# Second and third feed-forward: expert outputs drained by ScalarE and summed by GpSimd instead of VectorE

## The chip, the cores and the metric

The kernel runs on one core of one Trainium2 chip. The metric is the device time of one execution in microseconds (us). A core has TensorE (PE, matrix products into eight PSUM banks), VectorE (DVE), ScalarE (ACT), GpSimd (POOL) and a DMA queue engine (SP). Each engine works through its own list of instructions in order, and semaphores tie the lists together.

## The reference

Four pairs of gated layers update a residual `x` of 4 x 256 tokens by 128 features. The second and the third feed-forward are mixtures of experts, and the change lies in them:

```python
x = x + tanh(g_ffn[1]) * _L1_ffn_ref(_layernorm(x), ...)   # here "ffn1": 6 routed experts and a shared one
x = x + tanh(g_ffn[2]) * _L2_ffn_ref(_layernorm(x), ...)   # here "ffn2": 8 routed experts
# each: hidden = silu(x w1_e) * (x w3_e);  y_e = hidden w2_e
#       out = sum over e of weight[token, e] * y_e   (two experts per token have a weight that is not zero)
```

Around them stand the attentions: att1 (before ffn1), att2 (an mLSTM, before ffn2) and att3 (a retention, before the last feed-forward, a stack of four mixtures called moe0 to moe3).

## The kernel before

The tokens are two halves of 512 (`hf` 0 and 1), each four tiles (`T`) of 128 tokens. Everything is float32 and computed densely: every expert runs on all tokens and its output is weighted, with zero where it was not chosen. The halves are independent up to the end, so that the feed-forward of one half runs beside the attention of the other. One hand-written string, `ORDER`, lists the steps; every engine walks through the same string and issues its share of each step, so the string sets the order on each engine.

In ffn1 and ffn2 a step `u<k>` is one chunk of a first layer: PE makes the gate and the up product (128x512 each), ScalarE takes the gate out of its bank with Silu into `gated` (the helper `drain`, L711), VectorE multiplies it with the up product into `hidden` (L1795). ffn1 has one chunk per expert, ffn2 two. A step `y<e>` is the second layer of expert `e`: PE fills the one bank of ring "o" (two banks in the first half of ffn1) with `y_e`; then VectorE takes it out, in four instructions of 128x128 that multiply each token tile by its weight and add it to `acc` in SBUF (L1808 for the first expert, L1810 for the others; the shared expert of ffn1 is a plain copy, L1803). PE may refill the bank once `out_drained` says that it was read. The step `last` adds `acc` times the layer's gate to the residual (L1422), and `n0` to `n3` are the pieces of the next layer norm, with a reciprocal square root on GpSimd (L608).

What stands between: beside ffn1 of half 0 the steps `x<d>` and `s<d>` of att1 of half 1, where GpSimd multiplies shifted tokens (L657, four buffers) and VectorE reduces them (L1439); beside ffn1 of half 1 the steps `rows<h>` of att2, where ScalarE takes exponentials (L835) and VectorE multiplies with them (`sc`, L1838); beside ffn2 of half 1 the retention, whose normalisation `rn0` to `rn7` (L1543 to L1569) ends just ahead of `y7`. A part of the string:

```
u1 y0 u2 y1 u3 y2 att1.1: x5 s2 ffn1.0: u4 att1.1: x6 s3 x7 s4 x8 s5 x9 s6 x10 s7 ffn1.0: y3 u5 att1.1: x11 s8 x12
s9 ffn1.0: y4 u6 y5 att1.1: x13 s10 x14 ffn1.0: y6 last att1.1: s11 x15 s12 s13 s14 s15 scores soft v0 v1 ffn1.0: n0
```

Of the kernel before, what the change touches and what calls it, by code (L numbers as in the profile page):

```python
# [39 lines left out]
ALU = mybir.AluOpType  # L40
# [3 lines left out]
P = 128  # L44
# [264 lines left out]
def build(nc, x_in, ctx_in, ctxT_in, small_in, w0_in, w1_in, w2_in, w3_in, b2_in, out):  # L309
    with ExitStack() as stack:  # L310
# [3 lines left out]
        def sem(name):  # L314
            return stack.enter_context(nc.semaphore(name))
# [81 lines left out]
        def spare(at, *shape):  # L397

            return cut(arena, 2 * NW3 + at, *shape)
# [31 lines left out]
        own = scr(4608, T, D)  # L431
        prod1 = [spare(2048 + 512 * s, T, D) for s in range(3)] + sprod
        acc = spare(3584, T, D)

        grow = scratch[0:64, 0:S]
        row = [scratch[0:NB * MH, 512 * (1 + s):512 * (1 + s) + S] for s in range(4)]
# [49 lines left out]
        score_filled, score_drained = sem("score_filled"), sem("score_drained")  # L486
        turned_filled, turned_drained = sem("turned_filled"), sem("turned_drained")
        out_filled, out_drained = sem("out_filled"), sem("out_drained")
        negmax_ready = sem("negmax_ready")
        masked_ready = sem("masked_ready")  # L490
        logits_ready = sem("logits_ready")
# [101 lines left out]
        def _(pool):  # L593
# [49 lines left out]
            for part, name, hf in steps:  # L643
# [18 lines left out]
                    rsqrt(T)  # L662
                if part == "tail" and name != "moe3" and (name, hf) != ("ffn1", 1):
                    rsqrt(T)
                if part == "bias":
                    l = int(name[3])
                    if (l, hf) == (0, 0):
                        pool.wait_ge(b2_loaded, 16)
                    C = combs[hf][:, 0:T * E3].rearrange("p (t e) -> p t e", t=T)

                    def weighted_bias(dst, e):
                        return pool.tensor_tensor(dst, C[:, :, e].unsqueeze(2).broadcast_to([P, T, D]),
                                                  b2all[:, l, e, :].unsqueeze(1).broadcast_to([P, T, D]), ALU.mult)
# [25 lines left out]
        def _(act):  # L699
# [30 lines left out]
            for part, name, hf in steps:  # L730
# [80 lines left out]
                    drain(at[("a", "gate") + divmod(k, C)], gated[:, k % 2, :], ACT.Silu)  # L811
                if (part, name) == ("t2", "ffn2"):
                    weights(name)

                if name == "att2" and part == "flog":

# [495 lines left out]
        def _(dve):  # L1312
# [67 lines left out]
            def top2_of_sigmoids(comb, E, piece):  # L1380

                if piece < 2:
                    beaten(comb, E, piece)
                    return
                C = comb[:, 0:T * E].rearrange("p (t e) -> p t e", t=T)
                dve.wait_ge(weights_ready, seen(weights_ready))
                settle(dve.scalar_tensor_tensor(comb[:, 0:T * E], comb[:, 0:T * E], 1.5, pr[:, 0:T * E], ALU.is_lt, ALU.mult))
                settle(dve.tensor_reduce(rs4[:, 0:T], C, AX, ALU.add))
                settle(dve.tensor_scalar(rs4[:, 0:T], rs4[:, 0:T], 1e-8, None, ALU.add))
                settle(dve.reciprocal(rs4[:, T:2 * T], rs4[:, 0:T]))  # L1390
                settle(dve.tensor_tensor(C, C, bc(rs4[:, T:2 * T], [P, T, E], 2), ALU.mult))

            def top2_of_softmax(comb, E, piece=-1):

# [250 lines left out]
            for part, name, hf in steps:  # L1645
# [123 lines left out]
                if name == "ffn2" and part in ("t0", "t1", "t2"):  # L1769
                    top2_of_softmax(comb, R, int(part[1]))  # L1770
                if name == "ffn2" and part == "t3":
                    settle(softmax_weights(comb, R))
# [15 lines left out]
                if name in ("ffn1", "ffn2") and part[0] == "u":  # L1788
# [4 lines left out]

                    dve.wait_ge(act_drained, g.drained)
                    dve.tensor_tensor(hidden[:, e % 2, c, :], b_, gated[:, k % 2, :], ALU.mult).then_inc(dve_drained, 1)  # L1795
                if name in ("ffn1", "ffn2") and part[0] == "y":
                    e = int(part[1:])
                    turn = at["o", "y", e]
                    dve.wait_ge(out_filled, turn.filled)
                    y = BANK[turn.bank].rearrange("p (t d) -> p t d", t=T)  # L1800
                    g = e if name == "ffn2" else FFN1_ORDER[e]
                    if g == E1 and name == "ffn1":
                        last = dve.tensor_copy(acc, y)  # L1803
                    else:
                        for t in range(T):
                            w = comb[:, t * R + g:t * R + g + 1]
                            if e == 0:
                                last = dve.tensor_scalar(acc[:, t, :], y[:, t, :], w, None, ALU.mult)  # L1808
                            else:
# [270 lines left out]
```

## Time and profile before

| | |
|---|---|
| time, median of 3 runs (lowest, highest) | 769.5 us (769.01, 771.26) |
| the profiled execution's own time | 769.91 us |
| its span, first to last instruction | 768.1 us |
| PE busy | 659.0 us (86%) |
| VectorE busy | 472.3 us (61%) |
| ScalarE busy | 289.7 us (38%) |
| GpSimd busy | 133.5 us (17%) |
| granted TensorE clock, mean | 0.918 |

The busy times are sums over the whole span. The stages have different limits, so what a change in one of them is worth is read from the rows of that stage, and all times in the rows count from the start of the span.

### The profile page before, as it was taken

To read this page: it belongs to the slowest core of one execution; us is meant where nothing else is said; L and a number is where in the kernel's file an instruction comes from. 1 tells how busy PE (TensorE), PEld (TensorE's weight loads), DVE (VectorE), ACT (ScalarE), POOL (GpSimd) and SP (SyncE) were. 2 spreads that over 40 slices of the span, in tenths; PEclk is the share of its full clock that TensorE was granted. 3 is DMA by queue.
4 is the path that set the end of the run, shared out by engine and by line. 5 is a ranking of instruction groups with operands and counts; after the bars stand their busy time and mean duration, and the time that the engine had idled before them with its cause. 6 is when DMAs were issued, how large, how long until landed. Compare 5 with 4: busy or idle time off the path is not lost.

```text
span 768.1 us, 11965 instructions
## 1 busy us (share of the span) xinstructions
PE 659.0 (86%) x4634; PEld 465.6 (61%) x4634; DVE 472.3 (61%) x1372; ACT 289.7 (38%) x531; POOL 133.5 (17%) x145
## 2 busy tenths in 40 slices
PE   4489999899694799599999955996699999999997
PEld 2487767476452556356657643675387767767776
DVE  5467778428689566657786577536862584674732
ACT  2247767425021235342223321732423344343431
POOL 5200001005042200201000001400332042241510
PEclk9659999999987889899999986898779999999999
DMA  4730003220000000400101003200000200200000
GB/s 132 165 77 2 1 2 155 93 127 1 0 1 0 1 0 1 165 0 1 29 15 41 1 1 82 57 1 1 1 0 2 110 1 1 110 1 1 2 15 14
DMA packets 12008, 27.07 MB, mean 35 GB/s; under 512 B 816, under 2 KB 10288, under 8 KB 10800
## 3 DMA queue, kind: packets, MB, share of 16 engines
q1 hardware_dynamic: 11808, 26.17, 10.8%
q8 instruction: 37, 0.61, 0.3%
q10 hardware_dynamic: 144, 0.13, 0.1%
q14 instruction: 19, 0.16, 0.1%
HBM read 19.38 MB, written 0.52 MB: 26 GB/s over the span
## 4 chain that ended last, share of the span: by engine, by line
PE 71%; DVE 20%; ACT 3%; issue 2%; POOL 2%; DMA 1%; SPq 0%; DVEq 0%; ACTq 0%
PE bank L874 71%; DVE V L1334 3%; POOL RS L608 2%; DVE X L1422 1%; DVE st L1327 1%; DVE W_scratch L1942 1%; DVE V L1624 1%; DVE arena L1810 1%; DVE arena L1904 1%; DMA er<-W_scratch 1%; DVE base L1960 1%; DVE arena L1439 1%; DVE XN L1624 1%; DVE st L1615 1%; DMA X<-x_dram 0%
## 5 line engine op out<-in xcount | busy, mean ns | idle before, releaser
L711 ACT ACTIVATE hidden<-bank,small 128x512 f32<-128x512 f32 x154 | 105.8, 688 | 128.9 <-PE bank L874 128.8
L874 PEld LDWEIGHTS bank<-arena,hidden 128*128 128x128 f32 x1024 | 120.7, 196 | 10.4 <-issue 9.1
L874 PE MATMUL bank<-arena 128*128 128x512 f32 (+1 forms) x288 | 122.1, 565 | 1.3 <-DVE arena L1904 1.3
L608 POOL TENSOR_TENSOR RS<-VE,mhalf 128x4 f32<-128x4 f32 (+1 forms) x24 | 29.0, 1209 | 535.5 <-DVE VE L1620 282.0
L874 PE MATMUL bank<-arena,hidden 128*128 128x128 f32 x1024 | 121.2, 279 | 0.0
L874 PE MATMUL bank<-XT,W_scratch 128*128 128x512 f32 x200 | 98.9, 634 | 0.0
L1942 DVE SCALAR_TENSOR_TENSOR W_scratch<-bank,comb,W_scratch 128x128 f32<-128x128 f32 x128 | 36.0, 344 | 80.6 <-PE bank L874 80.5
L874 PEld LDWEIGHTS bank<-arena 128*128 128x128 f32 (+1 forms) x288 | 49.6, 184 | 51.1 <-issue 46.1
L874 PEld LDWEIGHTS bank<-W_scratch,hidden 128*128 128x128 f32 x560 | 66.8, 192 | 18.3 <-issue 14.6
L874 PE MATMUL bank<-W_scratch,hidden 128*128 128x128 f32 x560 | 69.1, 277 | 5.1 <-DVE hidden L1795 4.5
L874 PEld LDWEIGHTS bank<-XT,W_scratch 128*128 128x128 f32 x200 | 38.0, 204 | 38.4 <-issue 33.3
L711 ACT ACTIVATE gated<-bank 128x512 f32<-128x512 f32 x46 | 27.2, 597 | 71.7 <-PE bank L874 61.4
L1795 DVE TENSOR_TENSOR hidden<-bank,gated 128x512 f32<-128x512 f32 x46 | 31.5, 690 | 23.1 <-PE bank L874 18.0
L874 PE MATMUL bank<-small,hidden 128*128 128x128 f32 x256 | 38.5, 285 | 5.3 <-ACT hidden L721 2.4
L874 PE MATMUL bank<-small,XN 128*128 128x128 f32 x56 | 11.6, 344 | 30.9 <-DVE V L1624 13.9
L874 PEld LDWEIGHTS bank<-small,hidden 128*128 128x128 f32 x256 | 27.8, 142 | 15.6 <-issue 11.7
L1810 DVE SCALAR_TENSOR_TENSOR arena<-bank,comb,arena 128x128 f32<-128x128 f32 x104 | 29.2, 343 | 12.3 <-PE bank L874 11.7
L711 ACT ACTIVATE XT<-bank 128x512 f32<-128x512 f32 x14 | 8.3, 595 | 68.6 <-PE bank L874 68.5
L874 PE MATMUL bank<-q,er 49*128 49x32 bf16 (+1 forms) x512 | 22.2, 259 | 13.3 <-DMA er<-W_scratch 10.0
L760 ACT ACTIVATE hidden<-bank,negmax 128x128 f32<-128x128 f32 x64 | 23.7, 370 | 21.1 <-DVE negmax L1693 21.1
L1904 DVE TENSOR_SCALAR arena<-turned,small 128x512 f32<-128x512 f32 x32 | 23.0, 745 | 12.3 <-ACT turned L711 6.5
L761 ACT ACTIVATE hidden<-bank,negmax 128x256 f32<-128x256 f32 x64 | 30.5, 477 | 0.0
(237 smaller groups left out, 987.5 us busy)
## 6 DMA issues: line engine op xcount, KB each, us to landing
arena<-w_dram SPq DMA_DIRECT2D x4, 2048.0 KB, 8.2
W_scratch<-w_dram SPq DMA_DIRECT2D x1, 3072.0 KB, 9.9
q<-hidden SPq DMA_DIRECT2D x12, 128.0 KB
W_scratch<-w_dram SPq DMA_DIRECT2D x1, 1536.0 KB, 6.3
k<-W_scratch SPq DMA_DIRECT2D x12, 128.0 KB
q<-W_scratch SPq DMA_DIRECT2D x12, 128.0 KB
W_scratch<-w_dram SPq DMA_DIRECT2D x1, 1344.0 KB, 9.1
small<-small_dram SPq DMA_DIRECT2D x1, 1319.5 KB, 15.3
```

What stands on the lines that cost most here:

```text
L608: pool.tensor_tensor(RS[:, 0:n], VE[:, 0:n], mhalf[:, 0:n], ALU.pow).then_inc(rstd_ready, 1)
L711: act.activation(dst, src, func, **kw).then_inc(act_drained, 1)
L760: act.activation(pr_[:, 0:P], BANK[turn.bank][:, 0:P], ACT.Exp, bias=negmax[:, n % 4, 0:1])
L761: act.activation(pr_[:, P:3 * P], BANK[turn.bank][:, P:3 * P], ACT.Exp, bias=negmax[:, n % 4, 1:2]).then_inc(score_drained, 1)
L874: return pe.matmul(dst, lhsT, rhs, start=start, stop=stop, is_transpose=turn or None, skip_group_check=True)
L1327: last = dve.bn_stats(st6[:, t, :], src[:, t, :])
L1334: last = dve.tensor_scalar(dst[:, t, :], src[:, t, :], mv[:, t, 0:1], RS[:, t:t + 1], ALU.subtract, ALU.mult)
L1624: last = dve.tensor_scalar(dst[:, t, :], src[:, t, :], mv[:, t, 0:1], RS[:, t:t + 1], ALU.subtract, ALU.mult)
L1795: dve.tensor_tensor(hidden[:, e % 2, c, :], b_, gated[:, k % 2, :], ALU.mult).then_inc(dve_drained, 1)
L1810: last = dve.scalar_tensor_tensor(acc[:, t, :], y[:, t, :], w, acc[:, t, :], ALU.mult, ALU.add)
L1904: dve.tensor_scalar(xe[e % 2], turned[:, hf, :], sm("lng")[:, k:k + 1], sm("lnb")[:, k:k + 1], ALU.mult, ALU.add).then_inc(xe_ready[hf], 1)
L1942: last = dve.scalar_tensor_tensor(znew[:, t, :], BANK[turn.bank][:, t * D:(t + 1) * D], comb[:, t * E3 + e:t * E3 + e + 1], znew[:, t, :], ...
```

## The change

For the steps `y<e>` of ffn1 and ffn2, ScalarE takes the output out of the bank: four activations of 128x128 (Copy with the token's weight as scale; one plain copy of 128x512 for the shared expert). The first expert goes straight into `acc`, the others by turns into two buffers `weighted_out` in a free part of `hidden`. GpSimd then adds the buffer to `acc`, one 128x512 addition per expert but the first. VectorE has nothing to do in `y<e>`; in `last` it waits for all additions. ScalarE waits for an addition before it writes the same buffer again, for the weights (`chosen`) before the first weighted expert, and for `acc_taken` before it overwrites `acc`. `ORDER` is not changed.

```diff
+        weighted_out = [hidden[:, 0, 2 + s, :].rearrange("p (t d) -> p t d", t=T) for s in range(2)]
...
@@ gpsimd
+                if name in ("ffn1", "ffn2") and part[0] == "y" and part != "y0":
+                    e = int(part[1:])
+                    pool.wait_ge(out_drained, turns[name, hf, "o", "y", e].drained)
+                    pool.tensor_tensor(acc, acc, weighted_out[e % 2], ALU.add).then_inc(part_added, 1)
+                    pool.wait_ge(part_added, seen(part_added))
...
@@ scalar
+                if name in ("ffn1", "ffn2") and part[0] == "y":
...
+                    if e == 0:
+
+                        if (name, hf) != ("ffn1", 0):
+                            act.wait_ge(acc_taken, seen(acc_taken))
+                        dst = acc
+                    else:
+                        dst = weighted_out[e % 2]
+                    if e == (1 if name == "ffn1" else 0):
+                        act.wait_ge(chosen, seen(chosen))
...
+                    if e >= 3:
+                        act.wait_ge(part_added, seen.last(part_added) - 2)
+                    act.wait_ge(out_filled, turn.filled)
...
+                        for t in range(T):
+                            last = act.activation(dst[:, t, :], y[:, t, :], ACT.Copy,
+                                                  scale=combs[hf][:, t * R + g:t * R + g + 1])
+                    last.then_inc(out_drained, 1)
...
@@ vector
-                if name in ("ffn1", "ffn2") and part[0] == "y":
-                    e = int(part[1:])
-                    turn = at["o", "y", e]
-                    dve.wait_ge(out_filled, turn.filled)
...
-                                last = dve.scalar_tensor_tensor(acc[:, t, :], y[:, t, :], w, acc[:, t, :],
-                                                                ALU.mult, ALU.add)
-                    last.then_inc(out_drained, 1)
-                    dve.wait_ge(out_drained, turn.drained)
                 if name in ("ffn1", "ffn2") and part == "last":
-                    settle(residual(name, hf, acc))
+                    for e in range(1, E):
+                        seen(part_added)
+                    dve.wait_ge(part_added, seen.last(part_added))
+                    last = residual(name, hf, acc)
+                    last.then_inc(acc_taken, 1)
+                    dve.wait_ge(acc_taken, seen(acc_taken))
```

On GpSimd, beside ffn1 of half 0, the list before holds only the shifted products of att1 (the last figure of a shape is the width that is left):

```order
L657 TENSOR_TENSOR W_scratch<-XN,CX 128x4x96
L657 TENSOR_TENSOR W_scratch<-XN,CX 128x4x88
L657 TENSOR_TENSOR W_scratch<-XN,CX 128x4x80
L657 TENSOR_TENSOR W_scratch<-XN,CX 128x4x72
L657 TENSOR_TENSOR W_scratch<-XN,CX 128x4x64
```

Now the additions into `acc` (`arena<-arena,hidden`) stand between them, here those of `y3` to `y6`:

```order
L661 TENSOR_TENSOR W_scratch<-XN,CX 128x4x48
L672 TENSOR_TENSOR arena<-arena,hidden 128x512
L661 TENSOR_TENSOR W_scratch<-XN,CX 128x4x40
L661 TENSOR_TENSOR W_scratch<-XN,CX 128x4x32
L672 TENSOR_TENSOR arena<-arena,hidden 128x512 x2
L661 TENSOR_TENSOR W_scratch<-XN,CX 128x4x24
L661 TENSOR_TENSOR W_scratch<-XN,CX 128x4x16
L672 TENSOR_TENSOR arena<-arena,hidden 128x512
L661 TENSOR_TENSOR W_scratch<-XN,CX 128x4x8
```

The additions of `y1` and `y2` stand ahead of the product of width 88, so that all products from that one on come behind them.

On ScalarE, beside ffn1 of half 1, the list before goes from a Silu (`gated<-bank`) to the exponentials of a `rows` step (`W_scratch<-bank,a_tok`) and back, with a table load at each switch:

```order
L711 ACTIVATE gated<-bank 128x512 x5
L835 ACT_TABLE_LOAD
L835 ACTIVATE W_scratch<-bank,a_tok 128x256 x2
L835 ACTIVATE W_scratch<-bank,a_tok 128x128 x2
L711 ACT_TABLE_LOAD
L711 ACTIVATE gated<-bank 128x512 x2
```

Now the four weighted copies of `y2`, `y3` and `y4` (`hidden<-bank,comb`) stand in the same stretch; there are as many table loads as before:

```order
L847 ACTIVATE hidden<-bank,comb 128x128 x4
L720 ACTIVATE gated<-bank 128x512
L871 ACT_TABLE_LOAD
L871 ACTIVATE W_scratch<-bank,a_tok 128x256 x2
L871 ACTIVATE W_scratch<-bank,a_tok 128x128 x2
L847 ACTIVATE hidden<-bank,comb 128x128 x4
L720 ACT_TABLE_LOAD
L720 ACTIVATE gated<-bank 128x512
L847 ACTIVATE hidden<-bank,comb 128x128 x4
```

The copies of `y3` come behind the exponentials of `rows0`, and the next table load and Silu behind them.

## Rows read from the trace of the kernel before

**Rows 1.** Busy time of each engine in the stretch of ffn1, half 0.
```profile
core 0: us, PE busy (x) PEld busy (x) DVE busy (x) ACT busy (x) POOL busy (x), PEclk, DMA share, GB/s
221.00:237.00 16.00, 14.97 (x76) 10.02 (x76) 14.56 (x40) 4.27 (x6) 5.76 (x9) 1.00 0.01 2
```
**Rows 2.** Chain that ended last, same stretch: start, us, what.
```profile
231.77 1.13 DVE arena L1810 x4
...
237.41 1.04 DVE arena L1810 x4
238.48 0.76 DVE X L1422
```
**Rows 3.** Groups by line: busy, mean ns of one, idle before.
```profile
L1810 DVE SCALAR_TENSOR_TENSOR arena<-bank,comb,arena 128x128 f32<-128x128 f32 x104 | 29.2, 343 | 12.3 <-PE bank L874 11.7
```
**Rows 4.** Timeline of ScalarE in att0: two activations back to back.
```profile
100.51 0.37 ACT L760 ACTIVATE hidden<-bank,negmax 128x128 f32<-128x128 f32 x1 [2.94 <-DVE negmax L1693]
100.77 0.47 ACT L761 ACTIVATE hidden<-bank,negmax 128x256 f32<-128x256 f32 x1
```
**Rows 5.** Groups by line on GpSimd: two-tensor work on 128x512.
```profile
L672 POOL TENSOR_TENSOR W_scratch<-comb,W_scratch 128x512 f32<-128x512 f32 x24 | 25.6, 1066 | 1.3
...
L679 POOL TENSOR_TENSOR CX<-CX,W_scratch 128x512 f32<-128x512 f32 x16 | 20.5, 1278 | 1.3
...
L638 POOL TENSOR_TENSOR hidden<-hidden,gated 128x512 f32<-128x512 f32 x1 | 1.5, 1479 | 0.1
```
**Rows 6.** Busy time of line L657 alone, products x5 to x14.
```profile
core 0: us, POOL busy (x), PEclk, DMA share, GB/s
222.40:238.00 15.60, 6.08 (x10) 1.00 0.01 2
```
**Rows 7.** Timeline of PE: y2 and y6 of ffn1, half 0.
```profile
226.22 1.05 PE L874 MATMUL bank<-W_scratch,hidden 128*128 128x128 f32 x8
...
236.14 1.13 PE L874 MATMUL bank<-W_scratch,hidden 128*128 128x128 f32 x8 [1.03 <-DVE hidden L1795]
```
**Rows 8.** Timeline of ScalarE: exponentials of rows0 and rows2, ffn1, half 1.
```profile
287.97 1.36 ACT L835 ACTIVATE W_scratch<-bank,a_tok 128x256 f32<-128x256 f32 x4
...
297.98 1.36 ACT L835 ACTIVATE arena<-bank,a_tok 128x256 f32<-128x256 f32 x4 [1.87 <-PE bank L874]
```
**Rows 9.** Timeline of PE: y4 of ffn1, half 1.
```profile
289.20 1.05 PE L874 MATMUL bank<-W_scratch,hidden 128*128 128x128 f32 x8
```
**Rows 10.** Timeline of VectorE: last of ffn1, half 1, and att2's next product.
```profile
300.15 0.75 DVE L1422 SCALAR_TENSOR_TENSOR X<-arena,TG,X 128x512 f32<-128x512 f32 x1
...
303.17 1.02 DVE L1838 SCALAR_TENSOR_TENSOR W_scratch<-bank,arena 128x384 f32<-128x384 f32 x2 [0.68 <-PE bank L874]
```
**Rows 11.** Timeline of PE: y6 of ffn2, half 0.
```profile
380.10 1.95 PE L874 MATMUL bank<-W_scratch,hidden 128*128 128x128 f32 x16
```
**Rows 12.** Chain that ended last, from ffn2, half 0, to half 1.
```profile
382.52 0.61 ACT XT L711
...
386.22 1.14 DVE arena L1810 x4
...
394.44 45.09 PE bank L874 x396
```
**Rows 13.** Timelines of VectorE and GpSimd: one operation beside GpSimd and without it.
```profile
212.82 4.67 POOL L657 TENSOR_TENSOR W_scratch<-XN,CX 128x512 f32<-128x512 f32 x4 [1.28 <-issue]
...
214.15 1.25 DVE L1372 TENSOR_TENSOR rt<-lg 128x144 f32<-128x144 f32 x1
...
270.76 0.29 DVE L1372 TENSOR_TENSOR rt<-lg 128x144 f32<-128x144 f32 x1
```
**Rows 14.** Timelines of ScalarE and VectorE at the end of ffn2, half 1.
```profile
452.11 0.26 ACT L716 ACTIVATE arena<-arena 128x64 f32<-128x64 f32 x1 [3.32 <-DVE arena L1553]
...
453.80 0.23 DVE L1564 TENSOR_TENSOR arena<-arena 128x64 f32<-128x64 f32 x1
...
459.52 0.69 DVE L1581 TENSOR_TENSOR W_scratch<-bank,small 128x512 f32<-128x512 f32 x1 [0.62 <-PE bank L874]
```
**Rows 15.** Timeline of PE: eight records of one form, after an idle stretch and in full work.
```profile
212.64 6.50 PE L874 MATMUL bank<-XT,W_scratch 128*128 128x512 f32 x8
...
354.07 3.60 PE L874 MATMUL bank<-XT,W_scratch 128*128 128x512 f32 x8
```

More of the change, by code:

```diff
@@ L488, in build @@
         out_filled, out_drained = sem("out_filled"), sem("out_drained")
+        part_added = sem("part_added")
+        chosen = sem("chosen")
+        acc_taken = sem("acc_taken")
         negmax_ready = sem("negmax_ready")
@@ L813, in _ @@
                     weights(name)
+                if name in ("ffn1", "ffn2") and part[0] == "y":
+                    e = int(part[1:])
+                    R = E1 if name == "ffn1" else E2
+                    turn = at["o", "y", e]
+                    g = e if name == "ffn2" else FFN1_ORDER[e]
+                    if e == 0:
[6 more added lines that the diff above has]
+                        act.wait_ge(chosen, seen(chosen))
+                    if e >= 1:
+                        seen(part_added)
+                    if e >= 3:
+                        act.wait_ge(part_added, seen.last(part_added) - 2)
+                    act.wait_ge(out_filled, turn.filled)
+                    y = BANK[turn.bank].rearrange("p (t d) -> p t d", t=T)
+                    if g == E1 and name == "ffn1":
+                        last = act.activation(dst, y, ACT.Copy)
+                    else:
+                        for t in range(T):
+                            last = act.activation(dst[:, t, :], y[:, t, :], ACT.Copy,
+                                                  scale=combs[hf][:, t * R + g:t * R + g + 1])
+                    last.then_inc(out_drained, 1)
                 if name == "att2" and part == "flog":
@@ L1390, in top2_of_sigmoids @@
                 settle(dve.reciprocal(rs4[:, T:2 * T], rs4[:, 0:T]))
-                settle(dve.tensor_tensor(C, C, bc(rs4[:, T:2 * T], [P, T, E], 2), ALU.mult))
+                dve.tensor_tensor(C, C, bc(rs4[:, T:2 * T], [P, T, E], 2), ALU.mult).then_inc(chosen, 1)
             def top2_of_softmax(comb, E, piece=-1):
@@ L1771, in _ @@
                 if name == "ffn2" and part == "t3":
-                    settle(softmax_weights(comb, R))
+                    softmax_weights(comb, R).then_inc(chosen, 1)
                 if name == "ffn1" and part in ("t0", "t1", "t2"):
@@ L1795, in _ @@
                     dve.tensor_tensor(hidden[:, e % 2, c, :], b_, gated[:, k % 2, :], ALU.mult).then_inc(dve_drained, 1)
-                if name in ("ffn1", "ffn2") and part[0] == "y":
-                    e = int(part[1:])
-                    turn = at["o", "y", e]
-                    dve.wait_ge(out_filled, turn.filled)
[L1800 to L1809, printed above, removed]
-                                last = dve.scalar_tensor_tensor(acc[:, t, :], y[:, t, :], w, acc[:, t, :],
-                                                                ALU.mult, ALU.add)
-                    last.then_inc(out_drained, 1)
-                    dve.wait_ge(out_drained, turn.drained)
-                if name in ("ffn1", "ffn2") and part == "last":
-                    settle(residual(name, hf, acc))
+                if name in ("ffn1", "ffn2") and part == "last":
+                    for e in range(1, E):
+                        seen(part_added)
+                    dve.wait_ge(part_added, seen.last(part_added))
+                    last = residual(name, hf, acc)
+                    last.then_inc(acc_taken, 1)
+                    dve.wait_ge(acc_taken, seen(acc_taken))
                 if part in ("n0", "n1", "n2", "n3"):
```

## The prediction

> **What bounds the kernel now.** I read the chain of work that ended last first, then the busy times by stretch, then the timelines of each engine at the four places where a `y` or a `last` of ffn1 and ffn2 touches that chain. In ffn1 of half 0 the chain runs through VectorE: its weighted sums L1810 stand on it four times, from the one at 231.77 to the one at 237.41, and then `last` at 238.48 [rows 2]; VectorE is busy 14.56 of 16 us there, and TensorE 14.97 at a granted clock of 1.00, which is its upper level of 2.4 GHz [rows 1]. So two engines are near full. In ffn1 of half 1 and in both halves of ffn2 the chain is nearly all TensorE: 45 us without a break from 394.44 on [rows 12]. The weighted sums stand beside it there, and VectorE's relief is worth nothing except where a `y` ends a feed-forward.
>
> **What is taken off.** Per expert, four L1810 of 0.343 us [rows 3] that overlap and take 1.13 us together [rows 2]. In a stretch where TensorE fills the chain this is worth 0. Where VectorE is on the chain I have to see what is late next.
>
> **What one expert costs now.** ScalarE: the change's form (Copy, scale from memory, 128x128 out of a bank) is not in the trace. The nearest row is the exponential with a bias from memory: 0.37 us, and the next one starts 0.26 us later [rows 4]. Four are then 3 x 0.26 + 0.37 = 1.15 us. From above, if they did not overlap, 4 x 0.37 = 1.48. I take 1.15, as the shape and the operands are the same. GpSimd: an addition of two 128x512 tiles into one of them is L679 with 1.28 us; 1.07 and 1.48 are the quickest and slowest two-tensor rows of that size [rows 5]. I take 1.28, the same operation on sixteen instances, and 0.08 us between an addition and what follows it (1.3 us of idle time over the 16 [rows 5]). So the way from a filled bank to a finished sum grows from 1.13 us to 1.15 + 1.28 + about 0.1 for one more hand-over: 1.4 us more wherever somebody waits for it.
>
> **ffn1, half 0.** GpSimd has the products of att1 in the same list, and works in order. `y2` is in its bank at 226.22 + 1.05 = 227.27 [rows 7], out of it at 228.45. From there GpSimd has the five additions `y2` to `y6` and the ten products x5 to x14, which now come behind the additions: 5 x 1.28 + 6.08 [rows 6] + 5 x 0.08 = 12.9 us, so it is through at 241.3. (TensorE's and ScalarE's parts of `y6` are done by then: `y6` at 236.14 waited for VectorE [rows 7] and moves forward.) `last` can start at 241.4, against 238.48 [rows 2]: **2.9 us later**. Behind `last` in VectorE's list stand s11 to s15 and the softmax of att1, and TensorE waits for those, so all of it is paid. With 1.07 and no gaps it is 1.5, with 1.48 it is 3.9.
>
> **ffn1, half 1.** Ring "o" has one bank here, so TensorE's `y4` waits until `y3` was taken out. ScalarE has `y3` behind the exponentials of `rows0`, which end at 287.97 + 1.36 = 289.33 [rows 8]. The four copies end at 290.4, and `y4` starts at 290.45 and not at 289.20 [rows 9]: 1.25 us. The later steps keep their order behind it, so the exponentials of `rows2` end at 297.98 + 1.36 + 1.25 = 300.6 [rows 8]; the copies of `y6` stand behind them and end at 301.7, the addition at 303.05. `last` starts 2.95 us later than at 300.15 [rows 10]. Behind it on VectorE are n0 to n2 and then the next `sc` product, for which TensorE's chain waits; this had 0.68 us of slack [rows 10]. **2.3 us** are paid. Quick additions give 2.0; copies that do not overlap, with the slowest addition, 3.1.
>
> **ffn2, half 0.** An expert takes TensorE over 5 us and ScalarE 1.15 plus two Silu, so the copies of y0 to y5 are hidden by TensorE's products. At the end they are not: `y6` is filled at 380.10 + 1.95 = 382.05 [rows 11], its copies end at 383.25, and the drain of `XT` for the next half, on the chain at 382.52 [rows 12], starts 0.6 us later. Then `y7`: the chain's 1.14 us on VectorE [rows 12] become 1.15 + 1.28 + 0.1, another 1.35. The norm that the retention waits for follows, and then TensorE has no gap to make it good: **1.9 us**, from 1.6 to 2.6.
>
> **ffn2, half 1.** Copies and additions y0 to y6 lie beside TensorE again. `y7`'s weighted sum leaves VectorE behind `rn7`. That is 1.13 us off VectorE, but worth 0: the projection at 459.52 waited 0.62 us for TensorE, which hangs on `rn7` and not on `y7` [rows 14]. The addition costs something, however. ScalarE has `y7` behind the square root, which ends at 452.37 [rows 14]; copies until 453.5, addition until 454.9, over VectorE's L1564 at 453.80 [rows 14]. That is a product of two tiles in SBUF, and such a one takes 1.25 us beside GpSimd's products and 0.29 without them [rows 13]. If it is held until the addition ends, `rn7` and everything behind it is **1.0 us** later. From below 0 (it does not meet the addition), from above 1.3 (a whole addition). The Trainium skill ("SBUF — State Buffer", Who interferes with whom) says that whichever of the two starts first keeps the shared port for its whole instruction. By that it could as well be the addition that waits, for 0.23 us; this term would be 0 and the sum 7.1.
>
> Other additions meet only VectorE work that reads a PSUM bank, or single tiles, and I cost that at nothing. The same holds for the removed waits in `chosen`, and the semaphores of ScalarE's buffers (two of them, an expert apart).
>
> **Sum.** 2.9 + 2.3 + 1.9 + 1.0 = 8.1 us, on the profiled execution's 769.91 us: 778.0. The median of the runs is 0.4 below that execution, so I predict **777.6 us**. The bounds of the terms give 5.1 to 10.9, so 774.6 to 780.4 for this case.
>
> **Rivals.** (a) The relief counts, at one place: ffn1 of half 0. If `last` came as early as VectorE's list allows, the four L1810 of the chain, 4.3 us from the first to the last [rows 2], would go and the time would be 765.2. For it speaks that VectorE is nearly full there [rows 1]. Against it: `last` still needs `y6`. VectorE's relief can bring its 236.14 [rows 7] to 235.0, then 1.1 on TensorE, 1.15 on ScalarE and the addition; it decides at an addition of 1.1 us behind an empty list, and GpSimd's list is 12.9 us long. The Trainium skill ("Perfetto Trace Analysis", Optimizing Scalar/DVE Operations) says that if VectorE is saturated, moving work to ScalarE, or even GpSimd, may make sense, and adds that the shared read port may spoil it. 5%.
>
> (b) GpSimd's additions are much shorter than the nearest rows. At 0.5 us its list is through at 237.4 and the first term is -0.5, the others 1.5, 1.1 and 0.1: 2.2 in all, 771.7. From 0.5 us down the change is not slower than a measurement can tell. Against it: the sixteen L679 [rows 5]. 10%.
>
> (c) The new stalls of TensorE, 1 to 2 us each, bring its clock down. After the idle stretch ahead of 212.64, eight records took 6.50 us that take 3.60 in full work [rows 15]; that is mostly the lower level, 1.2 GHz. One such stretch adds 2.9: 780.5, and two 783.4. Against it: stalls near 1 us are in the chain now, as ahead of `y6` [rows 7], and the clock stays at 1.00 [rows 1]. 13%.
>
> **How the numbers follow.** The forecast has 72%, (a) 5, (b) 10, (c) 13. A measurement of this kernel can tell about 0.3%, 2.3 us: faster is below 767.2, slower above 771.8. (a) gives faster 0.05, most of (b) the 0.08 of no change, the rest is slower, 0.87. The range reaches down to the edge of (b) and up through one stretch of (c): 771.5 to 782.
>
> **What the profile of the changed kernel would show.** First, `last` of ffn1, half 0, some 2.9 us later than 238.48 with GpSimd's additions and products back to back ahead of it, and VectorE idle before it; if VectorE is idle for something else, my first term is wrong. Second, in ffn1 of half 1, `y4` on TensorE waiting for ScalarE, and `last` waiting for GpSimd. Third, the drain of `XT` behind the copies of `y6`, and `last` of ffn2, half 0, 1.9 us later. Fourth, one of the small products of the retention's norm at over 1 us. The groups: the copies at about 0.37 us each, the additions at 1.28. What would make me wrong: additions that take another time beside VectorE than beside the last layers, copies that cost more because their scale comes from memory, or a granted clock below 1.00 in a stretch where it is full now.

## The result and the profile after

The changed kernel takes **786.5 us** (median), the kernel before on the same chip 770.4; the recorded ratio is 1.018, with a 95% interval of 1.014 to 1.023 (the two medians alone give 1.021, since one of the four executions of the kernel before took 778.83). A second set gives 787.39 against 770.61, 1.0225 (1.0198 to 1.0251). The forecast was 777.6, from 771.5 to 782.0: the sign was right, the size was not. The first profiled execution of the changed kernel was a disturbed one of 2232 us; all rows below are of the second set's, with a span of 784.9 us against 768.1.

I read it at the places of the forecast, in the same order. First the stretch of ffn1, half 0 (busy times, as in [rows 1]), and the groups of the copies and the additions.

```profile
220.00:236.00 16.00, 15.94 (x71) 10.44 (x71) 8.88 (x19) 7.70 (x22) 8.08 (x9) 0.90 0.00 1
```
```profile
L672 POOL TENSOR_TENSOR arena<-arena,hidden 128x512 f32<-128x512 f32 x26 | 32.9, 1266 | 121.3 <-ACT hidden L847 121.2
L847 ACT ACTIVATE hidden<-bank,comb 128x128 f32<-128x128 f32 x104 | 29.7, 371 | 35.6 <-PE bank L910 33.1 <-POOL arena L672 2.4
```

VectorE is relieved as the change says, from 14.56 us [rows 1] to 8.88. TensorE is busy 15.94 us instead of 14.97, and its granted clock is 0.90 instead of 1.00. An addition takes 1.27 us, a copy 0.37, the prices of [rows 5] and [rows 4]. Now GpSimd's list in that stage and VectorE's `last` (timelines):

```profile
230.47 4.37 POOL L661 TENSOR_TENSOR W_scratch<-XN,CX 128x352 f32<-128x352 f32 x6
234.80 1.27 POOL L672 TENSOR_TENSOR arena<-arena,hidden 128x512 f32<-128x512 f32 x1
236.15 0.93 POOL L661 TENSOR_TENSOR W_scratch<-XN,CX 128x160 f32<-128x160 f32 x2
237.04 2.60 POOL L672 TENSOR_TENSOR arena<-arena,hidden 128x512 f32<-128x512 f32 x2
239.72 0.66 POOL L661 TENSOR_TENSOR W_scratch<-XN,CX 128x96 f32<-128x96 f32 x2
240.34 1.26 POOL L672 TENSOR_TENSOR arena<-arena,hidden 128x512 f32<-128x512 f32 x1
```
```profile
241.63 0.75 DVE L1458 SCALAR_TENSOR_TENSOR X<-arena,TG,X 128x512 f32<-128x512 f32 x1 [5.83 <-POOL arena L672]
```

GpSimd works without a gap and VectorE, the engine that was to be relieved, stands idle for 5.83 us until GpSimd's last addition is in. This is the line of [rows 2] where `last` started at 238.48. Next, ffn1 of half 1: `y4`, `last`, and TensorE's next wait, with the same wait in the kernel before as the last line.

```profile
292.69 1.16 PE L910 MATMUL bank<-W_scratch,hidden 128*128 128x128 f32 x8 [1.04 <-ACT hidden L847]
```
```profile
305.39 0.75 DVE L1458 SCALAR_TENSOR_TENSOR X<-arena,TG,X 128x512 f32<-128x512 f32 x1 [4.18 <-POOL arena L672]
```
```profile
308.28 1.29 PE L910 MATMUL bank<-XT,CT 32*128 32x256 f32 x8 [1.64 <-DVE W_scratch L1861]
```
```profile
303.87 0.92 PE L874 MATMUL bank<-XT,CT 32*128 32x256 f32 x8 [0.81 <-DVE W_scratch L1838]
```

`y4` waits for ScalarE and `last` for GpSimd, as forecast. The third line is `sc1g1` of att2.0, which needs the bank of `sc0g1`. It waited 0.81 us in the kernel before and waits 1.64 here, and its eight matmuls take 1.29 us; in the kernel before the same eight took 0.92. (Counts are those of the profile's records; a float32 matmul of the kernel stands as two.) TensorE has fallen to its lower level, 1.2 GHz: the granted clock from 308.28 to 312 is 0.55. Then ffn2: the drain of `XT`, TensorE's `y6` and `y7`, and at the end of half 1 an addition on GpSimd and a row of VectorE, the last line being the same row in the kernel before.

```profile
396.07 0.61 ACT L720 ACTIVATE XT<-bank 128x512 f32<-128x512 f32 x1
```
```profile
393.01 1.95 PE L910 MATMUL bank<-W_scratch,hidden 128*128 128x128 f32 x16
...
396.74 1.26 PE L910 MATMUL bank<-small,XT 128*128 128x8 f32 x8 [1.34 <-ACT XT L720]
397.86 3.45 PE L910 MATMUL bank<-W_scratch,hidden 128*128 128x128 f32 x16
```
```profile
470.08 1.26 POOL L672 TENSOR_TENSOR arena<-arena,hidden 128x512 f32<-128x512 f32 x1 [5.43 <-ACT hidden L847]
```
```profile
470.11 1.28 DVE L1599 TENSOR_SCALAR arena<-arena 128x64 f32<-128x64 f32 x1
```
```profile
453.57 0.20 DVE L1563 TENSOR_SCALAR arena<-arena 128x64 f32<-128x64 f32 x1
```

The drain starts 3.06 us after `y6` on TensorE; it was 2.42 [rows 11, 12]. `y7` takes 3.45 us of the same 16 matmuls that `y6` does in 1.95: lower level again, at a granted clock of 0.57 from 397.86 to 401.30. A VectorE row of 128x64 takes 1.28 us beside the addition, from the addition's start to its end, and 0.20 in the kernel before.

The largest loss is at a place that the forecast does not speak of, TensorE behind `cols` of att2.1. First the kernel before, then the changed one.

```profile
318.95 1.84 PE L874 MATMUL bank<-small,W_scratch 8*128 8x8 f32 x8 [6.81 <-DVE W_scratch L1480]
320.73 2.93 PE L874 MATMUL bank<-W_scratch,small 128*128 128x512 f32 x4
...
324.95 1.53 PE L874 MATMUL bank<-W_scratch,small 128*128 128x512 f32 x4 [0.87 <-ACT W_scratch L835]
...
329.21 1.56 PE L874 MATMUL bank<-W_scratch,small 128*128 128x512 f32 x4
```
```profile
324.95 1.84 PE L910 MATMUL bank<-small,W_scratch 8*128 8x8 f32 x8 [6.81 <-DVE W_scratch L1516]
326.71 2.93 PE L910 MATMUL bank<-W_scratch,small 128*128 128x512 f32 x4
...
330.94 2.90 PE L910 MATMUL bank<-W_scratch,small 128*128 128x512 f32 x4 [0.87 <-ACT W_scratch L871]
...
338.40 2.93 PE L910 MATMUL bank<-W_scratch,small 128*128 128x512 f32 x4
```

Both kernels come out of the same idle 6.81 us at the lower level (four such matmuls take 2.93 us). Before, the second four take 1.53: the level is back. After, the third four still take 2.93, and the granted clock (the figure behind the count) stays at 0.50:

```profile
330.00:340.00 10.00, 9.13 (x31) 0.50 0.01 2
```

TensorE's instructions in this stretch are the same in both kernels, and none of the moved work lies in it.

**The ledger.** The differences between the starts of these TensorE rows give a stage by stage account, in us; profiles of the experiments below stand beside it. A: first transposes of ffn1, half 0. B: `v0` of att1.1. C: `y0` of ffn1, half 1. D: `sc1g1` of att2.0. E: `cols` of att2.1. F: `sc1g1` of att2.1. G: first transposes of att3.0. H: `px` of att3.0.

| kernel | A-B ffn1.0 | B-C | C-D ffn1.1 | D-E | E-F | F-G ffn2.0 | G-H ffn2.1 |
|---|---|---|---|---|---|---|---|
| before | 38.63 | 28.20 | 27.93 | 15.08 | 17.84 | 56.96 | 61.78 |
| changed | 42.96 | 27.29 | 30.06 | 16.67 | 24.75 | 60.65 | 62.81 |
| only_ffn1_half0 | 41.29 | 28.43 | 27.93 | 15.09 | 17.83 | 58.60 | 61.78 |
| only_ffn1_half1 | 40.31 | 27.17 | 30.07 | 16.67 | 26.27 | 56.89 | 61.78 |
| only_ffn2 | 38.61 | 28.42 | 27.93 | 15.09 | 17.83 | 59.59 | 62.80 |
| after_busy_one | 42.98 | 27.85 | 30.06 | 16.71 | 16.68 | 59.03 | 62.80 |
| after_busy_stall | 41.28 | 28.40 | 30.28 | 15.08 | 19.83 | 60.40 | 62.79 |
| before_stalled | 38.61 | 28.16 | 28.63 | 15.08 | 24.88 | 56.96 | 61.78 |
| before_busy_one | 38.63 | 28.29 | 27.94 | 15.08 | 18.25 | 56.96 | 61.78 |
| before_busy_three | 37.61 | 26.97 | 27.93 | 15.09 | 24.38 | 56.96 | 61.79 |
| after_busy_three | 40.30 | 27.43 | 30.06 | 16.65 | 17.02 | 60.00 | 62.80 |
| scalar_vector_busy | 38.77 | 28.35 | 29.45 | 15.08 | 17.17 | 59.71 | 61.78 |
| vector_gpsimd_busy | 43.11 | 27.41 | 28.58 | 19.20 | 19.81 | 58.32 | 63.13 |
| before_busy_eight | 37.61 | 26.14 | 27.94 | 15.08 | 17.12 | 56.95 | 61.79 |
| after_busy_eight | 40.29 | 26.41 | 31.74 | 15.08 | 18.26 | 60.65 | 62.79 |

Some columns differ by a step of 1.6 to 1.7 us: the changed stages read 42.96 or 41.28 in A-B, 16.67 or 15.08 in D-E, and in F-G anything from 59.03 to 60.65. The step also comes in stages that a kernel does not change at all (only_ffn1_half1 in A-B, 40.31 against 38.63; only_ffn1_half0 in F-G, 58.60 against 56.96), so it is not a queue. The granted clock is 0.73 from 225 to 230 in the first of these two profiles and 0.66 from 340 to 345 in the second; it is 1.00 in these stretches of the kernel before. In A-B four of the eleven profiles whose gap ahead of A is not filled have the step, so that one profile does not show that the change brings it there.

From A to H the ledger adds 18.8 us, while the spans differ by 16.8: the changed kernel's profile is 1.1 us shorter ahead of A and 0.8 behind H, where the kernels are alike.

### The profile page after: what moved, and what is told of

Its sections match the earlier page's. It is cut to its first block, busy times and chain, and to the rows that moved or that the text cites. A ratio compares the mean times of both kernels' runs of the same rounds, so it can differ in the third digit from the quotient of the medians.

```text
span 2230.6 us, 12029 instructions
## 1 busy us (share of the span) xinstructions
PE 2163.0 (97%) x4634; PEld 1261.9 (57%) x4634; DVE 441.5 (20%) x1258; ACT 326.9 (15%) x645; POOL 164.1 (7%) x171
## 4 chain that ended last, share of the span: by engine, by line
PE 97%; DVE 2%; ACT 1%; issue 0%; DMA 0%; POOL 0%; DVEq 0%; ACTq 0%
PE bank L910 97%; ACT XT L720 0%; DMA X<-x_dram 0%; DVE X L1458 0%; ACT L858 0%; ACT turned L720 0%; ACT hidden L720 0%; ACT W_scratch L730 0%; ACT hidden L730 0%; DVE hidden L1667 0%; DVE arena L1486 0%; POOL arena L672 0%; DVE arena L1787 0%; DVE arena L1792 0%; DVE sums L1790 0%
## 5 line engine op out<-in xcount | busy, mean ns | idle before, releaser
L910 PEld LDWEIGHTS bank<-arena,hidden 128*128 128x128 f32 x1024 | 423.1, 571 | 52.4 <-issue 50.9
L910 PE MATMUL bank<-arena 128*128 128x512 f32 (+1 forms) x288 | 439.0, 1772 | 0.0
L910 PE MATMUL bank<-arena,hidden 128*128 128x128 f32 x1024 | 427.2, 690 | 0.0
L910 PE MATMUL bank<-XT,W_scratch 128*128 128x512 f32 x200 | 337.8, 1931 | 0.0
L910 PEld LDWEIGHTS bank<-W_scratch,hidden 128*128 128x128 f32 x560 | 234.4, 552 | 60.4 <-issue 53.9
L910 PEld LDWEIGHTS bank<-arena 128*128 128x128 f32 (+1 forms) x288 | 122.1, 443 | 234.8 <-issue 158.9
L910 PE MATMUL bank<-W_scratch,hidden 128*128 128x128 f32 x560 | 239.6, 671 | 0.4 <-DVE W_scratch L1909 0.4
L910 PE MATMUL bank<-small,hidden 128*128 128x128 f32 x256 | 108.6, 667 | 4.0 <-ACT hidden L730 2.4
L910 PE MATMUL bank<-W_scratch,small 128*128 128x512 f32 (+9 forms) x64 | 69.2, 1330 | 0.7 <-ACT W_scratch L871 0.7
L910 PE MATMUL bank<-small,W_scratch 128*128 128x128 f32 (+1 forms) x128 | 56.3, 650 | 9.2 <-DVE W_scratch L1516 6.8
```

Source lines behind the costliest of these rows:

```text
L910: return pe.matmul(dst, lhsT, rhs, start=start, stop=stop, is_transpose=turn or None, skip_group_check=True)
```

## Experiments

The ratios are against the kernel before on the same chip, and the chips differ from group to group. Its medians were 770.61 (the whole and its parts), 771.70 (one and three gaps), 771.31 (by engine, and eight gaps) and 770.38 (the stall).

**The changed kernel again, and its parts.** One or two of the four feed-forward halves take the new path, the others the old code:

```diff
-                if name in ("ffn1", "ffn2") and part[0] == "y" and part != "y0":
+                if (name, hf) in MOVED and part[0] == "y" and part != "y0":   # GpSimd; ScalarE and VectorE alike
```

The changed kernel:

> The changed kernel once more, for a trace of an undisturbed execution and for its time beside the kernel before on one chip. Measured first: about 16 us more than before, where I forecast 8. Theory A (queues): the waits that I listed are longer than I worked out; then the granted clock in full stretches stays at 1.00 and the lost time stands as idle time of TensorE at the four places (ffn1 half 0, ffn1 half 1, both ends of ffn2). Theory B (clock): the four waits are as I worked out, 8 us in all, and the other 8 us are TensorE's records at the lower level of 1.2 GHz behind the new stalls; the granted clock of ffn1 half 1 or of ffn2 then falls clearly below 1.00, and the same matmul forms get longer there.

Only half 0 of ffn1:

> The change made in ffn1 of half 0 alone; the other three feed-forwards keep VectorE's weighted sums. My term for this place: GpSimd's queue makes last 2.9 us later, so about 2.9 us above the kernel before (0.4%). If the clock theory is right for this place, more than 4 us, and the granted clock of what follows last is lower than before.

Only half 1 of ffn1:

> The change made in ffn1 of half 1 alone. My term: y4 waits for ScalarE and last for GpSimd, 2.3 us above the kernel before. Clock theory: TensorE, which ran here at 1.00, drops to its lower level behind the stall at y4, and the sum is 5 us or more.

Only ffn2:

> The change made in both halves of ffn2 alone. My terms: 1.9 us at the end of half 0 and 1.0 in half 1, so 2.9 us above the kernel before. Clock theory: behind the stall between the halves TensorE drops to its lower level, 6 us or more. A third reading, that the single places do little and only their sum brings something, would show as three runs within 1 us of the kernel before.

Measured: 787.39 for the whole (1.0225), 773.99 for half 0 (1.0058, 1.0027 to 1.0089), 778.45 for half 1 (1.0088, 1.0054 to 1.0121), 775.68 for ffn2 (1.0064, 1.0025 to 1.0103). In the ledger the stage that was changed gives the forecast's term three times: A-B +2.66 with TensorE at the same level as before, C-D +2.14, G-H +1.02. F-G of only_ffn2 is +2.63 for a forecast of 1.9, with a granted clock of 0.66 from 385 to 390 in it. And half 1 alone, forecast at 2.3, costs 7.8 by its median, with executions from 772.46 to 784.20. Its profile is of the longest; there E-F is 26.27, 8.4 us more than in the kernel before:

```profile
332.01 2.90 PE L912 MATMUL bank<-W_scratch,small 128*128 128x512 f32 x4 [0.87 <-ACT W_scratch L873]
...
339.48 2.93 PE L912 MATMUL bank<-W_scratch,small 128*128 128x512 f32 x4
...
345.80 2.93 PE L912 MATMUL bank<-W_scratch,small 128*128 128x512 f32 x4
```

Four groups in a row at the lower level, the last at 345.80. Single executions show how often a time some 7 us longer occurs, though not at which place it is lost: of the kernel before, over all sets, 15 of 84 took 776 us or more, of half 0 alone 4 of 12 over 778, of only_ffn2 4 of 12 over 782, of half 1 alone 5 of 7 over 777, and of the changed kernel all nine besides the one of 2232 us over 784.

**Idle gaps filled.** Matmuls that nobody reads go into a bank that the next step will overwrite, ahead of that step's wait; nothing else changes:

```diff
+            def busy(turn, key):
+                if BUSY.get(key):
+                    b_ = bank(turn)
+                    for _ in range(BUSY[key]):
+                        mm(b_[:, 0:512], ident, small[:, 0:512], start=True, stop=True)
...
                 if name == "att2" and part == "cols":
+                    busy(at["d", "cols"], ("att2", hf, "cols"))
                     b_ = bank(at["d", "cols"])
```

The changed kernel, one gap:

> The changed kernel with five more 128x512 matmuls that nobody reads, on the tensor engine ahead of `cols` of att2.1, where it otherwise stands idle 6.81 us; nothing else differs. Theory C (clock): the queues of the change cost some 8 us and the rest is TensorE's lower level, of which 6.9 us lies between `cols` of att2.1 and `u0` of ffn2.0; an engine that does not stand idle there keeps or regains its level, the stretch from `cols` to `u0` of ffn2.0 goes back from 26.10 to about 19.2 us, and the time from 787.4 to about 780.5 (782 if the five start at the lower level and take 8.6 us of a gap of 6.8). Rival Q (queues alone): the time is lost to waits on ScalarE and GpSimd, work put into an idle gap can't give any back: 787 to 789.

The kernel before, one gap:

> The same five matmuls in the kernel before. Theory C: the granted clock of 320 to 330 us, 0.79 there, rises to near 1.00, which is worth at most 2 us, and the runs of this kernel at 777 to 779 (5 of 24 so far) disappear: 768 to 770.5 in all of them. Rival Q: 770.6 as before, with one run in five at 777 or more.

The kernel before, three gaps:

> The kernel before with such matmuls in three idle gaps: four ahead of the first transposes of ffn1.0 (idle 4.61 us), nine ahead of `v0` of att1.1 (idle 10.47 us), five ahead of `cols` of att2.1. Theory C: the group of 6.50 us behind the first gap falls to 3.60, as where it runs at the full level (2.9 less), the 5.00 us behind the second to 2.65 and the 6.00 us after it to 3.6 (4.7 less, of which some is not on the path), and 1 to 2 us in the third: 762 to 766. Rival Q: 770.6; if the gaps hold more than the idle time shown, slower.

The changed kernel, three gaps:

> The changed kernel with such matmuls in the same three gaps (four, twelve, since the gap ahead of `v0` is 14.11 us here, and five). Theory C: the changed kernel then stands to the kernel before with the same three fillings as its queues alone make it, some 8 us slower: 770 to 775, that is 13 to 17 us less than without them. Rival Q: 787, the difference to the kernel before stays at 17.

Five useless matmuls in the changed kernel give **780.42** (1.0094, 1.0059 to 1.0130), as theory C had it: 8.7 us above the kernel before on its chip, where the unfilled one was 16.8 above. TensorE with the filling (five matmuls are x10):

```profile
319.86 4.56 PE L911 MATMUL bank<-small 128*128 128x512 f32 x10
326.73 1.02 PE L911 MATMUL bank<-small,W_scratch 8*128 8x8 f32 x8 [2.31 <-DVE W_scratch L1528]
...
331.57 1.53 PE L911 MATMUL bank<-W_scratch,small 128*128 128x512 f32 x4 [0.87 <-ACT W_scratch L872]
```

The second four take 1.53 again, and E-F is 16.68. What is left against the kernel before, in the same ledger: A-B 4.35, C-D 2.13, D-E 1.63, F-G 2.07, G-H 1.02, less 0.35 in B-C and 1.16 in E-F.

The kernel before with one gap: 769.70 (0.997, 0.9938 to 1.0001). None of its twelve executions took 776 us, as 7 of 24 of the unfilled one did on that chip, but four took more than the 770.5 that theory C allowed, up to 775.1. And the granted clock from 320 to 330 us did not rise to near 1.00: it is 0.68 in its profile, and E-F is 18.25, 0.4 more than without the filling. With three: 768.75 (0.9956, 0.9924 to 0.9988), not the 762 to 766 that I expected. The changed kernel with three: 780.17 (1.0116, 1.0062 to 1.0170), not the 770 to 775 of theory C and no better than with one; two of its six executions took 786 to 787. The profile of the kernel before with three gaps shows what filling leaves:

```profile
309.21 4.56 PE L875 MATMUL bank<-small 128*128 128x512 f32 x10
316.09 1.28 PE L875 MATMUL bank<-small,W_scratch 8*128 8x8 f32 x8 [2.31 <-DVE W_scratch L1492]
...
321.52 2.90 PE L875 MATMUL bank<-W_scratch,small 128*128 128x512 f32 x4 [0.87 <-ACT W_scratch L836]
```

The gap is filled as in the other kernel, and TensorE falls behind it nevertheless, as it does with one gap filled (four such matmuls take 2.90 us at 322.12 there). So by the executions filling makes the longest times rarer; it does not exclude the fall. The first two gaps are worth 1.0 us in A-B and 1.2 in B-C of that profile.

**By engine.** The change has two halves, and each was made alone, both with the one gap filled:

```diff
+                if name in ("ffn1", "ffn2") and (part[0] == "y" and int(part[1:]) >= 2 or part == "last"):   # VectorE
+                    e = E - 1 if part == "last" else int(part[1:]) - 1
+                    dve.wait_ge(out_drained, at["o", "y", e].drained)
+                    dve.tensor_tensor(acc, acc, weighted_out[e % 2], ALU.add).then_inc(part_added, 1)
```
```diff
+                        for t in range(T):   # VectorE in ScalarE's place, GpSimd adds
+                            last = dve.tensor_scalar(dst[:, t, :], y[:, t, :], comb[:, t * R + g:t * R + g + 1],
+                                                     None, ALU.mult)
```

ScalarE weights, VectorE adds:

> ScalarE takes the outputs out and weights them as in the change, but VectorE adds them (each at the place of the next one's old step); five matmuls ahead of `cols` of att2.1 keep TensorE busy there, as in after_busy_one (780.4 us; the kernel before with them 769.7). Theory Q2: of the 8 to 10 us that the queues cost, those of GpSimd go (2.6 in the first half of ffn1, 1.05 in the second of ffn2, and of each last addition 1.27 down to the 0.69 of a 128x512 VectorE product of two buffers), those of ScalarE stay (y4 behind the exponentials 1.25, the XT drain 0.6, the copy of 1.14 ahead of the addition): some 4 us are left, 773 to 775. Rival: what costs is the further pass over the data on ScalarE, whoever adds: 779 to 781.

VectorE weights, GpSimd adds:

> The other half: VectorE takes the outputs out and weights them, GpSimd adds; the same five matmuls. Theory Q2: ScalarE's part goes (y4 1.25, XT drain 0.6), GpSimd's stays (2.6 and 1.05, and the addition of 1.27 behind the last output in each of three stages): some 6 us over 769.7, 775 to 777. Rival: GpSimd's part is the small one, ScalarE's the large: 771 to 773.

Measured: 774.60 (1.0070, 1.0041 to 1.0099) and 776.84 (1.0076, 1.0048 to 1.0104), both medians as Q2 had them, and neither rival's. Three of twelve executions of the first took 781 to 783, and the profile of the second is of its longest execution, 786.50 (the other seven took 775 to 779). In C-D, where no level differs, the whole change costs 2.13, ScalarE's half 1.52, GpSimd's 0.65. A-B is 0.14 longer without GpSimd. With GpSimd's half alone A-B is 43.11, 4.48 more, of which some 1.7 can be the step of the level: the granted clock is 0.66 from 210 to 230. D-E, at 19.20, has TensorE at 0.69 from 308 to 320. One part of the expectation was wrong: its G-H holds no blocked VectorE row, because VectorE's own copies of `y7` come later there, and GpSimd's addition starts at 472.07, behind the rows of the norm; the 1.35 us in that column arise at its start, where the granted clock of the 20 us from 400 on is 0.91.

**The stall alone.** Why does the changed kernel lose E-F nearly always, as its times suggest? The first place where its profile shows a fall and that of the kernel before none is the 1.64 us ahead of `sc1g1`, for which `last` comes too late. (The expectations name `sc0g1`, the step ahead, whose bank it waits for.)

```diff
                 if name in ("ffn1", "ffn2") and part == "last":
+                    if (name, hf) == ("ffn1", 1):
+                        for k in range(2):
+                            settle(dve.tensor_tensor(hidden[:, 0, 2 + k % 2, :], CT[:, hf, :], CT[:, hf, :], ALU.mult))
                     settle(residual(name, hf, acc))
```
```diff
-                    both = [bank(at["d", "scores", h, b]) for h in heads]
+                    both = [bank(at["d", "scores", h, b]) for h in heads] if (part, hf) != ("sc0g1", 0) else []
...
+                        if (part, hf) == ("sc0g1", 0):
+                            both.append(bank(at["d", "scores", h, b]))
+                            if h == heads[0]:
+                                for _ in range(1):
+                                    mm(both[0][:, 0:512], ident, small[:, 0:512], start=True, stop=True)
```

The kernel before with the stall:

> The kernel before with two VectorE products of 128x512 that nobody reads (0.7 us each) ahead of `last` of the second half of ffn1; no queue of ScalarE or GpSimd is touched. The wait of TensorE ahead of `sc0g1` grows from 0.81 to about 1.6 us, as in the changed kernel. Theory S: 0.8 us from the stall itself, then `sc0g1` to `cols` 16.67 instead of 15.08, and in most runs the 6.9 us behind `cols`: 778 to 781. Rival: the stall alone, 771.5 to 772.5, with one run in five some 7 us higher as in the kernel before.

The changed kernel without it:

> The changed kernel with one 128x512 matmul that nobody reads (0.91 us) in the stall of 1.64 us ahead of `sc0g1` of att2.0, and nothing ahead of `cols`. Theory S (the stall is the cause): TensorE stays at the upper level there, `sc0g1` to `cols` goes back from 16.67 to 15.08 us, and the stretch behind `cols` falls no more often than in the kernel before, from 24.75 to some 17.8 us: 778 to 780 in most runs. Rival: the fall behind `cols` has to do with the load as a whole, or comes by itself: 785 to 788, with at most the 1.6 us gained.

The kernel before with two idle VectorE products: **776.91** (1.0078, 1.0047 to 1.0109); five of six executions at 776 or more, none of eleven of the kernel before on the same chip. Theory S had 778 to 781, the rival 771.5 to 772.5. TensorE:

```profile
303.99 0.92 PE L874 MATMUL bank<-XT,CT 32*128 32x256 f32 x8 [1.50 <-DVE W_scratch L1841]
...
319.07 1.84 PE L874 MATMUL bank<-small,W_scratch 8*128 8x8 f32 x8 [6.81 <-DVE W_scratch L1480]
...
325.06 2.90 PE L874 MATMUL bank<-W_scratch,small 128*128 128x512 f32 x4 [0.87 <-ACT W_scratch L835]
...
332.52 2.93 PE L874 MATMUL bank<-W_scratch,small 128*128 128x512 f32 x4
```

A stall longer by 0.69 us (1.50 against 0.81) costs 0.70 in its own stage and 7.0 in E-F, 15 us later. Theory S said that TensorE would fall at the stall as well; it did not (0.92). In the changed kernel, with the stall back at 0.81, D-E returns to 15.08 and E-F to 19.83; the median is 783.05 (1.0173, 1.0147 to 1.0199), 12.7 us above the kernel before on its chip instead of 16.8: 4.1 less, where S had expected 8 to 9 and the rival 1.6 at most. So the stall is one cause of the loss behind `cols`, and in the changed kernel not the only one. Whether its length does it, or that all behind it starts later, these runs do not separate.

**Eight gaps.** The two kernels with eight idle gaps of TensorE filled: the three from above, one ahead of the logits of ffn1, half 1, and four behind ffn2, in att3 and the first mixtures.

The kernel before:

> The kernel before with matmuls nobody reads in eight idle gaps of TensorE: the three of before, and 2 ahead of the logits of ffn1.1 (idle 2.92 us), 4 ahead of `px` of att3.0 (4.71), 7 and 4 ahead of the two first transposes of moe0 (8.65 and 5.28), 3 ahead of the logits of moe1.0 (3.77). Theory C: the stretches behind these gaps, at granted clocks of 0.55 to 0.81 in the kernel before, run nearer to 1.00; the 10.13 us of 64 matmuls behind the last gap fall to 7.5 and the 7.21 of 14 to about 6.3; with the 2 us of the three gaps some 5 us in all: 764 to 767. Rival: the level is not to be held in this way (in one profile with three gaps filled it still fell behind the third): 768 to 771.

The changed kernel:

> The changed kernel with the same eight gaps filled (twelve ahead of `v0`). Theory C with the queues' 8 to 10 us: 773 to 776, that is the filled kernel before and the queues. Rival: 780 as with one gap filled.

The kernel before takes **763.47** (0.9903, 0.9860 to 0.9945), faster than both kernels and 7.8 us under the unfilled one, a little under the 764 to 767 of theory C; its executions spread from 758.64 to 768.68, and its profile is of the shortest. The changed kernel takes 775.86 (1.0057, 1.0032 to 1.0082), as theory C had it; one of its seven executions took 785.62. TensorE behind the last of these gaps, in moe0 of half 1 (the kernel before, then with the gaps filled):

```profile
560.74 10.13 PE L874 MATMUL bank<-arena,hidden 128*128 128x128 f32 x64
```
```profile
546.13 3.70 PE L875 MATMUL bank<-small 128*128 128x512 f32 x8 [0.78 <-ACT hidden L712]
...
552.21 7.39 PE L875 MATMUL bank<-arena,hidden 128*128 128x128 f32 x64
```

The 64 matmuls behind the gap take 7.39 us instead of 10.13; 7.5 was expected. A-B of these two profiles, 37.61 and 40.29, is another measure of the first queue: 2.68 us, and 2.69 with three gaps.

## Why the prediction missed

**ffn1, half 0: right.** Forecast 2.9; 2.66 (only_ffn1_half0) and 2.68 (eight gaps). GpSimd's additions and products lie back to back, as computed. The other 1.7 us of the 4.33 in the changed kernel are the lower level (a granted clock of 0.66 from 220 to 225, where the kernel before has 1.00).

**ffn1, half 1: right.** `y4` 1.21 later within the stage (1.25 forecast), `last` 2.96 (2.95), `sc1g1` 2.13 (2.3).

**ffn2, half 0: right.** The drain of `XT` 0.64 later (0.6; by the prediction's own times, 383.25 less 382.52, it would have been 0.7), the stage 2.07 in the one profile of the moved stage with the level held (after_busy_one; 1.9 forecast). In the changed kernel itself it is 3.69, with `y7` at the lower level.

**ffn2, half 1: right in size, one row off.** 1.03 us (1.0). The row held is the single-tile L1599, just ahead of the product that I named; my reason, that only work on two tiles meets GpSimd, did not hold for this row. The addition starts at 470.08, the row at 470.11, and it ends 0.05 behind the addition. That the size still fits is partly luck: the row met is a neighbour, and it loses about as much. With VectorE adding instead of GpSimd (scalar_vector_busy) the stage is back at 61.78. The Trainium skill ("SBUF — State Buffer", Who interferes with whom) says that whoever issues first gets the shared pair of ports for the whole instruction. The trace agrees, since VectorE came second by 0.03 us; the 0 that the prediction took from this rule belongs to the case in which VectorE comes first.

**The relief: right at 0.** VectorE's busy time falls and its idle time ahead of `last` grows to 5.83. Rival (a) is out, and so is (b): 1.266 us an addition.

The four terms measure 2.66 + 2.13 + 2.07 + 1.03 = 7.9 us; forecast 8.1.

**The step that failed is rival (c)**, the sentence "stalls near 1 us are in the chain now, as ahead of `y6`, and the clock stays at 1.00", and what followed from it: 13%, 2.9 us for a stretch. (A granted clock below 1.00 where it was full stood among the prediction's own signs of being wrong.) Of the 18.8 us that the ledger adds from A to H, 10.9 are not queues: 1.7 in A-B, 1.6 in D-E, 6.9 in E-F, 1.6 in F-G, less 0.9 in B-C. Three things were wrong in it. A stretch can cost 7 us and not 2.9, since TensorE stayed low for 20 us, from 324.95 to 344.7, at a granted clock of 0.50. I looked for the loss directly behind a new stall, and most of it came behind an idle gap that was there before. And the row that I held against it, a clock of 1.00 past one stall, was one place of one execution, and its window ends at 237, less than 1 us behind that stall. The kernel before takes some 7 us longer in one execution of six, and its own trace had TensorE at the lower level up to 324.95. So its 17.84 us are probably the good outcome of a place where the bad one is 24.9: with the stall added it was 24.88, and with three gaps filled 24.38. That the long executions of the kernel itself lose their time there is not shown, as none of them has a profile.

What stays open: what else in the changed kernel, beside the stall ahead of `sc1g1`, makes the loss behind `cols` come in every execution, as far as the times tell, and why the level came back in time in most executions of the kernel before. Of the 10.9 us, only the 6.9 in E-F and the 1.6 in D-E were tested by experiments; the steps in A-B and F-G may be chance. With eight gaps filled the two kernels still differ by 12.4 us by their medians, of which 7.9 are the queues; in that profile of the changed kernel C-D, E-F and F-G hold another 4 to 5 us at the lower level.

## What to carry to other kernels

Taking work off a busy engine gains nothing where something else then ends later: VectorE was relieved in ffn1 and waited for GpSimd instead, whose list had been busy 5.76 of 16 us [rows 1]. The new hand-overs are paid wherever somebody waits: forecast at 1.4 us each, and at the end of ffn2, half 0, 2.07 less the 0.64 of the drain is as much. Before a change that adds stalls, look for the idle gaps of TensorE from which it comes out at its lower level; price each at what the work behind it costs at half the clock (7 us here), even if the profiled execution got through. A few matmuls that nobody reads, in such a gap, are a cheap test of it, and the kernel before with eight such gaps filled is the fastest version here.

## What the hardware showed that I had not expected

- TensorE stayed at 1.2 GHz while it was nearly always busy: in the changed kernel 9.13 of the 10 us from 330 on, at a granted clock of 0.50.
- Two VectorE products nobody reads, 0.7 us each, cost 6.5 us (776.91 against 770.38), most of it, by the profile, behind a gap 15 us later. With five matmuls nobody reads, the changed kernel is 8.7 us above the kernel before on the same chip instead of 16.8.
- Filling is no guarantee: behind the first of eight filled gaps, eight matmuls took 6.57 us, as unfilled [rows 15].
